# Three gather buffers per stage, added by VectorE, in place of gathers that add in flight

## What was changed

The first gather of a token wrote to `yacc`, the second and third added to it in the DMA. Now each of the three goes to a buffer of its own (both halves of `QQ[k]` and a part of `val`, which attention no longer needs), so that no gather waits for an earlier one. The order is all of stage 0, then all of stage 1. VectorE adds the three buffers, with two more operations a stage. Stage 0's sum moves from step 22 of VectorE's jobs to step 16, stage 1's from behind the last job to step 23. The gathers also wait for the end of attention, since they write into `val`.

```diff
--- before.py
+++ after.py
@@ -265,7 +265,9 @@
         xT = [prob[:, 6 + k] for k in range(2)]
         hid = [prob[:, 8 + k] for k in range(2)]
         yrow = [prob[:, k] for k in (10, 11, 4, 5)]
-        yacc = [QQ[k][:, 0:CH].bitcast(F32).rearrange("p (c d) -> p c d", d=D) for k in range(SORTED)]
+        vspace = val[:].rearrange("p b n c q e -> p (b n c q e)")
+        yacc = [[QQ[k][:, CH * j:CH * (j + 1)].bitcast(F32).rearrange("p (c d) -> p c d", d=D) for j in range(2)]
+                + [vspace[:, CH * k:CH * (k + 1)].rearrange("p (c d) -> p c d", d=D)] for k in range(SORTED)]
         gaterow = vtmp[:].rearrange("p k c f -> p (k c f)")[:, 0:D]
         spart = ghi[:, 0:2, 0:B * M]
         shift = h2f[:].rearrange("p c d -> p (c d)")[:, 0:B * H * C].rearrange("p (b h c) -> p b h c", b=B, c=C)
@@ -750,16 +752,11 @@
 
             for k in range(YRING):
                 pool.wait_ge(y_wr[k], 16 * len(range(k, GROUPS, YRING)))
-            for k in range(K):
-                for s in range(SORTED):
-                    if k:
-                        pool.wait_ge(gath[s], 16 * QC * k)
+            pool.wait_ge(pv_done, CLASSES)
+            for s in range(SORTED):
+                for k in range(K):
                     for i in range(QC * s, QC * (s + 1)):
-                        if k:
-                            p.indirect_dma_start(yacc[s][:, i % QC], None, ys_d, line_of(i, k), compute_op=ALU.add
-                                                 ).then_inc(gath[s], 16)
-                        else:
-                            p.indirect_dma_start(yacc[s][:, i % QC], None, ys_d, line_of(i, k)).then_inc(gath[s], 16)
+                        p.indirect_dma_start(yacc[s][k][:, i % QC], None, ys_d, line_of(i, k)).then_inc(gath[s], 16)
 
         @block.scalar
         def _(act):
@@ -1391,7 +1388,9 @@
             def stage_sum(p):
                 dve.wait_ge(gath[p], 16 * QC * K)
                 part = xT[0].rearrange("p (c d) -> p c d", d=D)
-                link(v.tensor_tensor(part, yacc[p], over_classes(gaterow, QC), ALU.mult))
+                link(v.tensor_tensor(part, yacc[p][0], yacc[p][1], ALU.add))
+                link(v.tensor_tensor(part, part, yacc[p][2], ALU.add))
+                link(v.tensor_tensor(part, part, over_classes(gaterow, QC), ALU.mult))
                 a = att[p][:]
                 v.tensor_tensor(a, a, part, ALU.add).then_inc(sum_ok[p], 1)
                 dve.wait_ge(sum_ok[p], 1)
@@ -1403,9 +1402,10 @@
                     low_part(g - 1)
                 for use in JOB_SIDE.get(g, []):
                     takers[use[0]](use)
-                if g == EXPERTS + LAG + 3:
+                if g == EXPERTS:
                     stage_sum(0)
-            stage_sum(1)
+                if g == EXPERTS + LAG + 4:
+                    stage_sum(1)
             for k, c in enumerate(END_PARTS):
                 dve.wait_ge(end_mm, k + 1)
                 a = att[LAST][:, c]
```

## The program it belongs to

```python
x = x + ga * attention(layernorm(x) * (1 + ca) + sa)
h = layernorm(x) * (1 + cb) + sb
shared = relu(h @ sW1 + sb1) @ sW2 + sb2
probs = softmax(h @ router_W + router_b)
top_p, top_i = top_k(probs, 3)              # cw: top_p at top_i, 0 elsewhere
ye = relu(einsum('nd,edh->neh', h, eW1) + eb1) @ eW2 + eb2
x = x + gb * (shared + einsum('ned,ne->nd', ye, cw))
```

## The kernel as it stood

| | |
|---|---|
| time, median of 3 runs | 380.97 us (380.18 to 381.61) |
| the profiled execution: its time, its span | 382.12 us, 380.3 us |
| TensorE busy | 333.4 us (88%) |
| ScalarE busy | 288.0 us (76%) |
| VectorE busy | 171.9 us (45%) |
| GpSimd busy | 91.9 us (24%) |
| gate of a dense job, L1348, VectorE | 748 ns, 30 times |
| low part of a dense job, L1356, VectorE | 684 ns, 26 times |
| high part of a dense job, L853, ScalarE | 632 ns, 26 times |
| gathers that add, L759, GpSimd, on the chain that ended last | 4% of the span |

### Profiler output for the unedited kernel

One profiled execution on the slowest core, in us unless ns is written; L12 is line 12 of the kernel. 1 busy time (PEld: TensorE's weight loads), 2 busy tenths in 40 slices (PEclk: granted clock), 3 DMA queues, 4 the chain that ended last, 5 costly groups with the idle time before them and its releaser, 6 DMA issues.

```text
span 380.3 us, 6635 instructions
## 1 busy us (share of the span) xinstructions
PE 333.4 (88%) x2387; PEld 146.6 (39%) x2387; DVE 171.9 (45%) x543; ACT 288.0 (76%) x284; POOL 91.9 (24%) x102
## 2 busy tenths in 40 slices
PE   4879889999999999999895958999999895799995
PEld 2632222323323232332231213223227793567763
DVE  6993115234254203355247042050104772768695
ACT  3679999999999999999996447599965582435342
POOL 4890001601000001000003676200000000588850
PEclk9999999999999999999998695599999999699999
DMA  7688999060000999300000114117533589278241
GB/s 245 222 316 292 285 362 323 7 249 2 0 3 5 314 383 386 107 2 1 2 0 10 49 50 132 42 51 208 175 94 92 158 247 308 97 237 250 35 84 59
DMA packets 39555, 55.92 MB, mean 147 GB/s; under 512 B 3872, under 2 KB 22850, under 8 KB 38752
## 3 DMA queue, kind: packets, MB, share of 16 engines
q1 hardware_dynamic: 35756, 51.92, 41.3%
q0 software_dynamic: 3328, 3.16, 4.1%
q10 hardware_dynamic: 436, 0.39, 0.3%
HBM read 34.92 MB, written 22.51 MB: 151 GB/s over the span
## 4 chain that ended last, share of the span: by engine, by line
PE 49%; DVE 14%; issue 10%; ACT 9%; POOL 8%; DMA 6%; another core or an unknown queue 1%; SPq 1%; POOLq 0%; DVEq 0%; ACTq 0%
PE acc L1604 22%; PE slot L1512 13%; ACT prob L824 8%; POOL QQ L759 4%; PE spare L1465 3%; POOL QQ L762 2%; DMA ys_d<-prob 2%; DVE oT L1126 2%; PE slot L1665 2%; PE slot L1653 1%; PE spare L1555 1%; DVE prob L1365 1%; DMA KK<-kw 1%; DVE stats L954 1%
## 5 line engine op out<-in xcount | busy, mean ns | idle before, releaser
L824 ACT ACTIVATE prob<-slot 128x1536 f32<-128x1536 f32 x171 | 235.6, 1464 | 27.3 <-PE slot L1512 20.4
L1604 PE MATMUL acc<-prob,val 128*9 128x512 f32 x1024 | 141.3, 626 | 5.1 <-DVE oT L1126 3.3
L1512 PE MATMUL slot<-QQ,KK 32*128 32x512 f32 (+1 forms) x768 | 95.8, 421 | 11.7 <-ACT prob L824 9.4
L1512 PEld LDWEIGHTS slot<-QQ,KK 32*128 32x128 f32 x768 | 45.2, 193 | 136.3 <-ACT prob L824 92.5
L1126 DVE COPY oT<-acc 128x512 f32<-128x512 f32 x16 | 11.0, 690 | 69.5 <-PE acc L1604 69.5
L853 ACT ACTIVATE ghi<-prob 128x512 fp32r<-128x512 f32 x26 | 16.4, 632 | 24.3 <-DVE prob L1348 22.0
L671 POOL TENSOR_TENSOR rstd<-rstd,power 128x8 f32<-128x8 f32 (+1 forms) x4 | 5.4, 1346 | 113.2 <-DVE rstd L965 113.2
L1132 DVE RECIPROCAL rden<-spare 128x16 f32<-128x16 f32 x16 | 4.1, 258 | 56.5 <-PE spare L1465 56.5
L762 POOL DMA_INDIRECT QQ<-ys_d,line x8 | 8.1, 1012 | 87.7 <-DMA ys_d<-prob 85.6
L1348 DVE SCALAR_TENSOR_TENSOR prob<-slot,bcol,KK 128x512 f32<-128x512 f32 x30 | 22.1, 748 | 15.9 <-DMA ys_d<-prob 8.9
L1604 PEld LDWEIGHTS acc<-prob,val 128*9 128x9 f32 x1024 | 15.6, 89 | 35.1 <-issue 28.8
(11 more groups left out here) (280 smaller groups left out, 352.9 us busy)
## 6 DMA issues: line engine op xcount, KB each, us to landing
KK<-cw_d SPq DMA_DIRECT2D x6, 1024.0 KB
KK<-wcat SPq DMA_DIRECT2D x32, 128.0 KB, 2.0
KK<-kd SPq DMA_DIRECT2D x14, 256.0 KB, 5.3
QQ<-qd SPq DMA_DIRECT2D x14, 256.0 KB, 5.8
KK<-kw SPq DMA_DIRECT2D x14, 256.0 KB, 6.5
xs_d<-ffT SPq DMA_DIRECT2D x1, 2580.0 KB, 13.6
rows<-xs_d SPq DMA_DIRECT2D x10, 258.0 KB, 4.0
ys_d<-prob SPq DMA_DIRECT2D x10, 256.0 KB, 4.2
```

The costliest lines, as they stand in the source:

```text
L824: nc.scalar.activation(ring[:, at:at + n * CH], slot[u % 2][:, 0:n * CH], ACT.Exp, scale=SCALE).then_inc(exp_done, 1)
L1512: return mm(dst, KK[n][r, s, c * M:(c + 1) * M], QQ[n][r, lo:hi], start=True, stop=True, tile_position=(32 * q, 0))
L1604: last = mm(acc[32 * q:32 * q + HD + 1], val[:, b, n, c, q, :], prob[:, (G * cl + q) % RING], start=c == 0, stop=c == C - 1, tile_position ...
```

## Forecast, written ahead of the run

The prediction took TensorE to set the last stage's pace, with VectorE barely keeping up; its terms, -0.85 + 0.5 + 0.3 - 0.4 = -0.45 us, led to 380.4 us, range 379.0 to 381.6.

## Timing with the edit

The changed kernel takes 399.85 us (median of 10 runs, 394.03 to 405.55); the kernel before, beside it, 381.29 us (10 runs, 379.49 to 384.97). The change makes the kernel slower, by 4 to 5%, where a change within 0.5% was held the likeliest.

A forecast was written before the change was run, and what follows sets the result against it.

The forecast's parts named there:

- The forecast's terms: Last stage: first gain -0.85, later rows +0.5, second sum +0.3, earlier store -0.4, together -0.45 us.
- GpSimd's chain leaves the path: Last stage: 24 plain gathers end near 356 us instead of 367.6; what this frees was called small.
- TensorE sets the pace of the last stage: From about 325 us TensorE runs the 32 expert jobs; VectorE keeps up with little to spare.
- the way to a slower end that it held strongest: VectorE without slack, both longer sums reach TensorE nearly whole: balance +2.2 us, 383.2 us; slower was given 0.07.
- the small terms: Last stage: gain of at most about 0.85 us at the first sum, earlier store, later rows, second sum's cost.
- The term for the store: End of the kernel: sending the second sum's store 12 us earlier should give 0.3 to 0.5 us.
- 0.5 us for later rows of stage 2: Gates of jobs 17 to 19 come about 2 us later; rows for the transposes at 355.34 us slip about 0.5 us.
- 0.3 us for the second sum: Stage 1's sum, near 360.4 us, should find its data and cost TensorE 0.3 us.

## Afterwards

### Why the prediction was wrong

**The main cause.** The forecast was 380.4 us, range 379.0 to 381.6; measured were 399.85 us. (The forecast's terms, -0.45 us on 380.97, come to 380.5.) Gathers that add started every 1.96 us; plain ones, one behind the other, every 1.27 us ((357.2 - 327.9) / 23). In that rhythm the semaphore increments of TensorE's matmuls, by which a waiting engine learns that a matmul is done, reach VectorE late, by up to 20.7 us, until 3 to 4 us behind the last gather. VectorE's gates and TensorE then stand still by turns: the gates of dense jobs 1 to 10 took 33.97 us where they had taken 15.57. With VectorE's sums put back to their old places the kernel still took 399.1 us; with the gathers slowed to one every 1.87 us by a fill, and everything else of that kernel kept, it took 381.88 us; with waits between groups of four 381.16 us. The kernel before took 380.84 us beside these three.

**The step that failed** is the first: "GpSimd's chain leaves the path". Faster gathers were taken as a gain or as nothing, and the step looked only at who waits for the gathers' data. What a faster GpSimd does to the engines that don't wait for it was no term of the sum; that term is +18.4 us in the profiled run. So the forecast's statement that TensorE sets the pace of the last stage held for the kernel before and not for the changed one, and the way to a slower end that it held strongest (both longer sums reaching TensorE nearly whole, 383.2 us) was the wrong one: with the sums put back the time stayed at 399.1 us.

**It could have been suspected from the trace of the kernel before.** VectorE's gates of jobs 7, 8 and 9 there:

```profile
335.07 0.75 DVE L1348 SCALAR_TENSOR_TENSOR prob<-slot,bcol,KK 128x512 f32<-128x512 f32 x1 [1.20 <-PE slot L1685]
337.26 0.75 DVE L1348 SCALAR_TENSOR_TENSOR prob<-slot,bcol,KK 128x512 f32<-128x512 f32 x1 [1.44 <-PE slot L1685]
...
339.44 0.75 DVE L1348 SCALAR_TENSOR_TENSOR prob<-slot,bcol,KK 128x512 f32<-128x512 f32 x1 [0.83 <-PE slot L1685]
```

They waited for TensorE, though their matmuls had ended 1.3, 2.1 and 2.9 us before they started. That lies at the end of its eight plain gathers and up to 3.5 us behind them (the last one ended at 335.94), and in the changed kernel the gaps begin with the same gate. The 24 scatters of the tokens, from 206 to 240 us, do it too. They go in three groups of eight, within a group one every 1.28 to 1.30 us, and increments of TensorE's score matmuls (L1512) come up to 5.9 us late before (235.74 to 241.59) and 5.7 us in the changed kernel (234.29 to 239.99). The waits of the changed kernel from 205 to 245 us:

```profile
ACT prob L821 <- remote: 11.3, 3, 4.2
...
DVE lg L1171 <- remote: 7.2, 1, 7.2
```

A wait for "remote" on a single core is one that wants an explanation. What the late increments cost during attention was not measured.

**What held.** The run of 24 gathers was forecast at 30.3 us and took 30.2 (327.94 to 358.12). VectorE no longer waited for gathered data, and each sum took 2.9 us in four operations (VectorE's timeline of the changed kernel):

```profile
370.42 0.68 DVE L1391 TENSOR_TENSOR prob<-QQ 128x512 f32<-128x512 f32 x1
371.14 0.69 DVE L1392 TENSOR_TENSOR prob<-prob,val 128x512 f32<-128x512 f32 x1
371.87 0.69 DVE L1393 TENSOR_TENSOR prob<-prob,vtmp 128x512 f32<-128x512 f32 x1
372.59 0.69 DVE L1395 TENSOR_TENSOR att<-att,prob 128x512 f32<-128x512 f32 x1
```

**What the small terms came to.** With the hold-back gone (gathers slowed by the fill, sums at their old places), gates 1 to 10 took 14.29 us instead of 15.57: the little hold-back of the kernel before went too. Little of that reached the end: from gate 1 to the start of stage 1's sum it was 48.54 us instead of 48.94. From there to the end of the span it was 6.96 us instead of 6.23, since the sum at the end is 1.5 us longer, and the last addition, which had waited 0.57 us, follows it without a gap. The whole is within 0.5% of the kernel before. The term for the store, 0.3 to 0.5 us for sending stage 1's results earlier, missed: from the end of the last addition to the end of the span it is 3.6 us in the changed kernel, which sends them early (398.5 to 402.1) and 3.5 us before (376.8 to 380.3), so nothing was won there. The other terms, 0.5 us for later rows of stage 2 and 0.3 us for the second sum, can't be read apart under the gaps.

**The clock.** TensorE's idling had a small price of its own: the granted clock averages 0.64 from 339.43 to 361.32 us, since it is at the lower of its two levels (1.2 GHz) from 345.5 to 365.9 us, after TensorE had stood 3.54 us ahead of 345.15; the matmul at 345.50 us takes 0.63 us where its like at 338.18 took 0.39. Most of the 1.2 us behind gate 10 may be that; no run separates it.

**What stays open.** Why the increments are held back was not found: the trace shows that they come late and in order, not where they wait. Busy DMA engines alone are not it: their mean share is 0.38 from 339.43 to 361.32 us, and 0.46 from 340.70 us to the end of the kernel before, where no gate from 342 us on waited for a late increment. All runs had indirect transfers of 128 lines; direct ones from GpSimd's queue were not tried.

### What to carry to other kernels

Ask of a faster engine not only who waits for it, but what its new rhythm does to engines that don't. Where GpSimd issues indirect DMAs beside TensorE's work, keep them spaced (one every 1.87 us, or four and a wait, were harmless here; one every 1.27 us was not, and one every 1.37 us cost 3 to 19 us from run to run), and compare when a waiting engine starts with when the matmul that it waits for ran. Work that is hidden has no need to end sooner: the last gather that adds ended at 367.6 us, and the sum that needs it began at 374.1.

### What the runs showed of the hardware

A matmul's row alone does not say when its semaphore increment arrives. In this trace it comes 0.01 to 0.05 us behind the recorded end, but up to 20.7 us behind it while indirect DMAs leave GpSimd every 1.27 us. The delays start some gathers into a run (the first late gate, at 339.43 us, could have started at 336.4, behind the seventh gather's start at 335.62) and end 3 to 4 us behind its last instruction (358.12 us); gates of VectorE that ended in the same microseconds (340.18, 344.50 and 352.96 us) released ScalarE within 0.04 us. The Trainium skill, page "Perfetto Trace Analysis", section "Tensor Engine Instruction (MATMUL, LD_WEIGHTS)", says that a matmul's recorded end is estimated, and that the increment is pushed when PSUM has confirmed the data and then still has to spread, which the profiler does not show. The trace agrees with that order: the increments lie behind the recorded ends, by the times given above.
